# Eight experts on gathered 128-row tiles instead of on every token, in a one-core transformer layer

## The chip, the core and the metric

The program runs on one core of a Trainium2 chip. The metric is the device time of one execution in microseconds: 4480.38 us in the median of three runs (4477.59 to 4487.87). All data are float32.

## The reference

Four sequences of 512 tokens with 256 channels (2048 tokens) pass a block of attention (32 heads, a gated delta rule) and then two feed-forward parts. The change lies in the last of these, a mixture of experts:

```python
base_y = _silu_mul(x @ base_gate_up) @ base_down          # 256 -> 2 x 512 -> 256
probs = softmax(xf @ gate_w)                              # 8 experts
w, idx = top_k(probs, 2);  w = w / w.sum(-1)
comb[n, idx] += w                                         # two nonzero weights per token
for e in range(8):
    out = out + comb[:, e:e + 1] * (_silu_mul(xf @ expert_gate_up[e]) @ expert_down[e])
return out + base_y                                       # and the residual x
```

`_silu_mul(gu)` is silu of the first half of the columns times the second half. Only two experts have a nonzero weight for a token.

## The kernel before

The program is a row of blocks. At the end of each, all engines meet. The first blocks are the norm and the attention; they are the same in both kernels. `feed_forward` then runs these:

- `norm_transpose` (twice, for the two feed-forward parts): VectorE makes normed rows, 128 tokens by 256 channels, in 16 groups; TensorE transposes them; ScalarE writes the result to `zT` (channels on partitions, tokens as columns). The second call adds the residual first, for which SP loads the input rows, 4 x 512 KB, each load waiting for the one before. The rows themselves live in a ring of four.
- `gated_mlps` with the name `f_`: the dense network of 1024 hidden units, done as two networks of 512 (`F // I` passes).
- `route`: TensorE multiplies by `gate_w`; VectorE makes the softmax, finds the best two and writes `comb`, one weight for each token and expert, zero where the expert isn't chosen.
- `gated_mlps` with the name `e_`: nine networks of 512, the base network and the eight experts, each on all 2048 tokens.
- a block that stores `acc` in four transfers of 512 KB.

Within `gated_mlps` a network g goes over four blocks k of 512 tokens. `first_product` takes four chunks m of 128 hidden units; in each, the gate half and the up half are two matmuls (256 channels in two parts) with the weights as the stationary operand and 512 tokens as columns. ScalarE takes silu of the gate half, VectorE multiplies it by the up half into `mid`. `second_product` (L1576) makes 128 tokens by 256 channels from four matmuls on 256 columns, four times, and VectorE adds it to `acc`, times the token's weight for that expert. TensorE does the first product of a block before the second product of the one before. SP loads a network's weights, three transfers of 512 KB, into one of two buffers once the network two before is done with it (L1534, L1537); the first load is issued when the stage starts. The experts run in a hardware loop of four pairs, so semaphore thresholds are computed in registers by instructions of the helper `at` (L67).

The order of the work on each engine is the order in the code; there is no scheduler. Gate halves lie in the PSUM banks PJ, up halves in SC, second products in MI and CH.

Of the kernel before, what the change touches and what calls it, by code (L numbers as in the profile page):

```python
# [38 lines left out]
I = 512  # L39
LN_EPS, RMS_EPS, L2_EPS = 1e-5, 1e-6, 1e-6  # L40
# [4 lines left out]
def shape_constants():  # L45
# [3 lines left out]
    for m in LEVELS[:5]:  # L49
# [7 lines left out]
        "c_ident": np.eye(128, dtype=np.float32),  # L57
        "c_eye": np.tile(np.eye(SUB, dtype=np.float32).reshape(1, SUB * SUB), (64, 1)),
# [1280 lines left out]
def norm_transpose(nc, ident, acc, banks, zT, w_dram, x_dram, layer):  # L1339

    with ExitStack() as ctx:
# [9 lines left out]
        rows = sb("nrows", [128, 4, D])  # L1351
        w = sb("nw", [128, DC])
        x = sb("nx", [128, NT, D])
# [5 lines left out]
        def _(sp):  # L1359
# [5 lines left out]
            else:  # L1365
                sp.dma_start(w[:, :], w_dram.rearrange("(c p) -> p c", p=128), allow_slow_non_contiguous=True).then_inc(loaded, 16)

        @block.vector
        def _(dve):
# [20 lines left out]
            for i in range(NT):  # L1390
                if i >= 4:
                    dve.wait_ge(tr_done, 2 * (i // 4))
                if layer:
                    dve.tensor_scalar(rows[:, i % 4, :], acc[:, i, :], mv[:, i, 0:1], r[:, 2, i:i + 1],
                                      ALU.subtract, ALU.mult).then_inc(rows_ready, 1)
                else:
                    dve.tensor_scalar(rows[:, i % 4, :], acc[:, i, :], r[:, 2, i:i + 1], None, ALU.mult).then_inc(rows_ready, 1)
# [15 lines left out]
        def _(pe):  # L1413
            for i in range(4):
                pe.wait_ge(rows_ready, 4 * i + 4)
                for c in range(DC):
                    if i:
                        pe.wait_ge(z_ready, 2 * (i - 1) + c + 1)
                    for n in range(4):
                        mm = pe.transpose(banks[c][:, 128 * n:128 * n + 128], rows[:, n, 128 * c:128 * c + 128], ident[:, :])  # L1420
# [73 lines left out]
def gated_mlps(nc, name, acc, banks, zT, load_up, load_down, first, pairs, comb):  # L1494


    NB = TOK // 512
    NI = I // 128
    with ExitStack() as ctx:
# [6 lines left out]
        up = sb("up", [128, 2, DC, 2 * I])  # L1506
        down = sb("down", [128, 2, NI, D])
# [3 lines left out]
        up_loaded, down_loaded = [sem("up_loaded0"), sem("up_loaded1")], [sem("down_loaded0"), sem("down_loaded1")]  # L1511
        gate_done, up_done, silu_ready, mid_ready = (sem(n) for n in ("gate_done", "up_done", "silu", "mid_r"))
        down_done, acc_step = sem("down_done"), sem("acc_step")
        passes = first + 2 * pairs
        PG, PU, PD = banks[0:2], banks[2:4], banks[4:6]

        def run(eng, one):

            for g in range(first):
                one(g, g % 2, g // 2)  # L1520
            if pairs:
                with eng.Fori(0, pairs) as i:
                    for j in range(2):
                        one(first + 2 * i + j, (first + j) % 2, i + (first + j) // 2)
# [4 lines left out]
        def _(sp):  # L1529
            def one(g, q):  # L1530
                if not isinstance(g, int) or g >= 2:
# [181 lines left out]
```

## Time and profile before

| | |
|---|---|
| median of three runs | 4480.38 us |
| profiled execution | 4485.05 us |
| its span, first to last instruction | 4483.3 us |
| TensorE busy | 4019.5 us (90%), 54784 matmul instructions |
| VectorE / ScalarE / GpSimd busy | 2980.3 / 2283.3 / 2004.0 us |
| granted TensorE clock, mean | 0.964 |
| DMA | 79.60 MB, mean 18 GB/s |

Stages on the profile's clock: norm and attention to about 3465 us, first `norm_transpose` to 3488, dense network to 3664, second `norm_transpose` to 3700, route to 3723, base and experts to 4475, stores to 4483. A float32 matmul of the program appears as two matmul records, a transpose as one. The end of a matmul record is modelled and overlaps the next one, so distances between starts tell more than lengths. Idle time in brackets is that of the engine just before the row, with what ended it.

### The profile page before, as it was taken

The page shows a single profiled execution, that of the slowest core. Times are in us where ns is not written, and L with a number is a line of the kernel's source. Part 1 is how long each engine was busy: PE and PEld are TensorE (multiplying, and loading weights), DVE is VectorE, ACT ScalarE, POOL GpSimd, SP SyncE. Part 2 cuts the span into 40 slices and gives each one's busy share as a digit, 9 for nine tenths or more (in the row PEclk, how much of TensorE's full clock was granted, in tenths as well). Part 3 has the DMA queues.
Part 4 walks back from the last instruction along what each step waited for, and adds up shares of the span by engine and source line. Part 5 has one row for each costly group of instructions (what it writes and reads, how often), then busy time and mean ns, then how long its engine had stood idle before and what let it go on. Part 6 is the DMA issues. An engine that isn't in the chain of part 4 may idle for free. (4 is left out here: it accounts for less than half of the span.)

```text
span 4483.3 us, 138805 instructions
## 1 busy us (share of the span) xinstructions
PE 4019.5 (90%) x54784; PEld 2715.9 (61%) x54784; DVE 2980.3 (66%) x4666; ACT 2283.3 (51%) x4011; POOL 2004.0 (45%) x3243
## 2 busy tenths in 40 slices
PE   4799989998999999989989998999986878999999
PEld 2566666666666666666666666666664445565555
DVE  3788887887888788878878877888883132222222
ACT  2566666666666666666666666666663111111110
POOL 0556665665665556655666665566662000000000
PEclk8899999999999999999999999999997888999999
DMA  1000010000000000000000000000000001000000
GB/s 32 14 16 16 18 21 15 16 16 16 17 16 16 16 16 16 18 19 18 16 16 15 18 16 16 16 17 17 19 13 5 28 19 38 19 14 23 19 14 19
DMA packets 292776, 79.60 MB, mean 18 GB/s; under 512 B 224736, under 2 KB 286496, under 8 KB 292128
## 3 DMA queue, kind: packets, MB, share of 16 engines
q1 hardware_dynamic: 292128, 70.63, 7.5%
q8 instruction: 446, 7.31, 0.7%
q14 instruction: 202, 1.65, 0.1%
HBM read 55.91 MB, written 14.68 MB: 16 GB/s over the span
## 5 line engine op out<-in xcount | busy, mean ns | idle before, releaser
L1008 DVE SCALAR_TENSOR_TENSOR y<-PJ,par,y 128x509 f32<-128x509 f32 (+2 forms) x1152 | 859.0, 746 | 33.7 <-ACT y L1252 6.6
L472 POOL TENSOR_TENSOR kq<-kq,tot 128x512 f32<-128x512 f32 x384 | 439.3, 1144 | 940.5 <-PE SC L657 692.0
L927 DVE TENSOR_TENSOR kq<-kq,tot 128x1024 f32<-128x1024 f32 x384 | 620.2, 1615 | 60.9 <-PE SC L657 56.5
L1252 ACT ACTIVATE y<-PJ,par 128x512 f32<-128x512 f32 x384 | 263.9, 687 | 553.0 <-PE PJ L614 539.5
L657 PEld LDWEIGHTS SC<-kq 128*32 128x32 f32 x20480 | 372.3, 113 | 226.0 <-issue 173.7
L657 PE MATMUL SC<-kq 128*32 128x128 f32 x20480 | 442.2, 238 | 60.0 <-issue 46.9
L1603 ACT ACTIVATE e_act_g<-PJ 128x512 f32<-128x512 f32 x144 | 86.1, 598 | 648.5 <-PE PJ L1563 648.5
L1619 DVE TENSOR_TENSOR e_mid<-e_act_g,SC 128x512 f32<-128x512 f32 x144 | 99.0, 688 | 396.9 <-PE SC L1563 351.6
L823 PE MATMUL MI<-wop,og 128*128 128x256 f32 x1024 | 274.6, 391 | 38.5 <-POOL og L511 36.2
L498 POOL TENSOR_TENSOR xs<-xs,pr 64x15 f32<-64x15 f32 (+7 forms) x960 | 271.1, 282 | 75.2
L495 POOL TENSOR_TENSOR pr<-lb,xs 64x15 f32<-64x15 f32 (+7 forms) x960 | 250.8, 261 | 79.0 <-DMA lb<-a_dram 3.5
L1563 PE MATMUL PJ<-zT,e_up 128*128 128x512 f32 x576 | 272.5, 596 | 12.7 <-DMA e_up<-in_L_ffn_base_gate_up 12.7
L1563 PE MATMUL SC<-zT,e_up 128*128 128x512 f32 x576 | 271.1, 593 | 0.0
L1133 ACT ACT_TABLE_LOAD x207 | 265.6, 1283 | 3.5
L614 PE MATMUL PJ<-hT,w_q 128*128 128x512 f32 x512 | 248.5, 608 | 8.0 <-DVE y L1008 5.6
L614 PE MATMUL PJ<-hT,w_k 128*128 128x512 f32 x512 | 247.1, 605 | 2.2 <-ACT dec L1236 2.2
L550 POOL TENSOR_TENSOR tot<-tot 128x256 f32<-128x256 f32 (+4 forms) x320 | 237.0, 741 | 25.5
L614 PE MATMUL PJ<-hT,w_v 128*128 128x512 f32 x512 | 241.1, 593 | 3.0 <-DVE y L1008 3.0
L823 PEld LDWEIGHTS MI<-wop,og 128*128 128x128 f32 x1024 | 181.8, 193 | 97.0 <-issue 66.2
L1076 DVE TENSOR_TENSOR acc<-acc,MI 128x512 f32<-128x512 f32 x256 | 175.1, 684 | 42.3 <-PE MI L823 39.0
L950 DVE COPY_PREDICATED comp<-masks,SC 128x512 f32<-128x512 uint32 x192 | 139.2, 725 | 96.0 <-PE SC L657 96.0
L1563 PEld LDWEIGHTS SC<-zT,e_up 128*128 128x128 f32 x576 | 109.8, 191 | 138.6 <-issue 134.8
(203 smaller groups left out, 8408.7 us busy)
## 6 DMA issues: line engine op xcount, KB each, us to landing
xmc<-x_dram SPq DMA_DIRECT2D x128, 64.0 KB, 2.5
e_up<-in_L_ffn_expert_gate_up SPq DMA_DIRECT2D x16, 512.0 KB, 4.6
w_k<-in_L_attn_wk SPq DMA_DIRECT2D x32, 128.0 KB, 3.5
w_q<-in_L_attn_wq SPq DMA_DIRECT2D x32, 128.0 KB, 2.8
w_v<-in_L_attn_wv SPq DMA_DIRECT2D x32, 128.0 KB, 2.5
wo<-in_L_attn_wo SPq DMA_DIRECT2D x32, 128.0 KB, 2.2
a_dram<-c16b SPq DMA_DIRECT2D x64, 64.0 KB, 2.9
lb<-a_dram SPq DMA_DIRECT2D x64, 64.0 KB, 2.1
```

What stands on the lines that cost most here:

```text
L472: pool.tensor_tensor(kv[:, :, 0, :], kv[:, :, 0, :], bc(up, m), ALU.mult).then_inc(kr_step, 1)
L495: pool.tensor_tensor(pr[:, 0:n, 0:j + 1], bc(lb[:, j, j + 1:SUB], j + 1), tiles_bc(xs[:, j, 0:j + 1], n), ALU.mult).then_inc(sub_step, 1)
L498: pool.tensor_tensor(xs[:, j + 1:SUB, 0:j + 1], xs[:, j + 1:SUB, 0:j + 1], pr[:, 0:n, 0:j + 1], ALU.subtract).then_inc(sub_step, 1)
L550: pool.tensor_tensor(dst, two[:, :, 0], two[:, :, 1], ALU.mult).then_inc(tot_step, 1)
L614: mm = pe.matmul(PJ[u][:, :], w_in[x][:, d, :], hT[:, d, S * b:S * b + S], start=(d == 0), stop=(d == DC - 1))
L657: mm = pe.matmul(SC[32 * g:32 * g + 32, o:o + 32 * z], kq[r][:, 2, u, lo:lo + 32], kq[r][:, 0:z, u, lo:lo + 32], start=True, stop=True)
L823: mm = pe.matmul(MI[:, D * n:D * n + D], og[:, q // TPB, tile(q % TPB)], wop[:, :], start=True, stop=True)
L927: dve.tensor_tensor(qv, qv, low.unsqueeze(1).unsqueeze(3).to_broadcast([128, 2, nb, m]), ALU.mult).then_inc(kq_step, 1)
L1008: dve.scalar_tensor_tensor(out=y[u][:, s:], in0=PJ[u][:, 0:S - s], scalar=par[:, TAPS * x + j:TAPS * x + j + 1], in1=y[u][:, s:], op0=ALU. ...
L1133: act.preload_act_table_set(("natural_log_exp_and_others", "silu_and_others", "sigmoid_and_others")[k])
L1252: act.activation(y[u][:, :], PJ[u][:, :], ACT.Copy, scale=par[:, TAPS * x + 3:TAPS * x + 4]).then_inc(tap_ready, 1)
L1563: mm = pe.matmul(bank[m % 2][:, :], up[:, q, c, lo:lo + 128], zT[:, c, 512 * k:512 * k + 512], start=(c == 0), stop=(c == DC - 1))
```

## The change

The experts no longer run on all tokens. In short:

1. The weights of the dense network are issued in the norm ahead of it (`load_weights`). While the dense network runs, SP issues the base network's weights, 13 clears of a buffer `xs_dram` in memory (39 x 128 rows of 256 channels) and all eight experts' weights, which then stay on chip.
2. The second `norm_transpose` keeps all 16 groups of rows. After `route`, a new block `plan` ranks the tokens of each expert: two matmuls with a triangle and a square of ones count, some 40 VectorE operations make for each token its two row numbers in `xs_dram` (each expert's rows begin at a multiple of 128) and its two weights, and for each of the 39 tiles the offset of its expert's weights.
3. The base network runs on token blocks 0 and 1 while GpSimd scatters the rows to `xs_dram`, 32 indirect transfers of 128 rows; the block ends when all have landed.
4. `experts` goes over 39 tiles of 128 rows: load, two transposes, four matmuls on 512 columns (now the rows are stationary and the weights, at an offset read into a register from `which`, are the columns), silu and multiply, four transposes, four matmuls on 256 columns, copy, store to `y_dram`.
5. The base network runs on token blocks 2 and 3 while GpSimd gathers each token's two result rows, 32 indirect transfers; VectorE then adds them to `acc` times their weights (`join`), and SP stores each quarter when it is joined.

NTILE is the number of tiles that is enough for any routing, and all are computed.

```diff
+NTILE = (TOPK * TOK + E * 127) // 128
+NROW = 128 * NTILE
...
-        up = sb("up", [128, 2, DC, 2 * I])
-        down = sb("down", [128, 2, NI, D])
+        up, down = weights
...
+            sync_more(sp)
+        @block.gpsimd
+        def _(pool):
+            pool_more(pool)
...
+def plan(nc, banks, before, count, comb, index, weight, which, plan_loaded):
...
+            done(dve.tensor_scalar(chosen[:, :, :], ce, 0.0, None, ALU.is_gt))
...
+            done(dve.tensor_scalar(which[:, 0, :], npast[:, :], -1.0, 2.0 * DC * I, ALU.add, ALU.mult))
...
+def experts(nc, ident, banks, wu, wd, which, xs_dram, y_dram, loaded, stored):
...
+        XT, MT = banks[4], banks[5]
+        G, U, Y = banks[0:2], banks[2:4], banks[6:8]
...
+            for t in range(RING):
+                load(t)
+            for t in tiles:
+                sp.wait_ge(y_ready, t + 1)
+                sp.dma_start(y_dram[128 * t:128 * t + 128, :], ys[:, t % RING, :]).then_inc(stored[t % RING], 16)
+                load(t + RING)
...
+            def up(t):
...
+                at0 = pe.value_load(which[0:1, 0, t:t + 1], min_val=0, max_val=(E - 1) * DC * 2 * I)
+                pe.wait_ge(x_ready, t + 1)
+                for k, (bank, done, free) in enumerate(((G, gate_done, silu_ready), (U, up_done, mid_ready))):
+                    if t >= 2:
+                        pe.wait_ge(free, t - 1)
+                    for c in range(DC):
+                        mm = pe.matmul(bank[t % 2][:, :], xT[:, t % 2, c, :], fu[:, bass.ds(at0 + (2 * c + k) * I, I)],
+                                       start=(c == 0), stop=(c == DC - 1))
+                    mm.then_inc(done, 1)
...
+            turn_rows(0)
+            turn_rows(1)
+            up(0)
+            for t in tiles:
+                turn_mid(t)
+                up(t + 1)
+                down(t)
+                turn_rows(t + 2)
...
+            for t in tiles:
+                silu(t + 1)
+                out_rows(t)
+                rows(t + 2)
...
+            multiply(0)
+            for t in tiles:
...
+                dve.tensor_copy(mT[:, t % 2, :, :].rearrange("p m n -> p (m n)"), MT[:, :]).then_inc(m_ready, 1)
+                multiply(t + 1)
...
+            def scatter(pool):
+                pool.wait_ge(cleared, 16 * (NTILE // 3))
+                for i in range(NT):
+                    for r in range(2):
+                        pool.indirect_dma_start(xs_dram, bass.IndirectOffsetOnAxis(ap=index[:, r, i:i + 1], axis=0),
+                                                rows[:, i, :], None).then_inc(scattered, 16)
+            def scattered_all(sp):
+                sp.wait_ge(scattered, 16 * 2 * NT)
+            gated_mlps(nc, "b_", acc, banks, zT, base, 1, range(BEFORE), base_loaded, scattered_all, scatter, nothing)
+        experts(nc, ident, banks, wu, wd, which, xs_dram, y_dram, e_loaded, stored)
...
+                        pool.indirect_dma_start(parts[:, i, r, :], None, y_dram,
+                                                bass.IndirectOffsetOnAxis(ap=index[:, r, i:i + 1], axis=0)).then_inc(gathered[i // 4], 16)
...
+                        dve.scalar_tensor_tensor(out=acc[:, i, :], in0=parts[:, i, r, :], scalar=weight[:, r, i:i + 1],
+                                                 in1=acc[:, i, :], op0=ALU.mult, op1=ALU.add).then_inc(joined, 1)
...
+            gated_mlps(nc, "c_", acc, banks, zT, base, 1, range(BEFORE, NB), base_loaded, store, gather, join)
```

The order on TensorE in the expert stage before, in the hardware loop (a block's first product, then a second product; ISA and REGISTER_ALU are register instructions):

```order
L67 ISA [waits e_up_loaded1]
L1563 MATMUL PJ<-zT,e_up 128x512 [waits e_silu]
L1563 MATMUL PJ<-zT,e_up 128x512
L1563 MATMUL SC<-zT,e_up 128x512 [waits e_mid_r]
L1563 MATMUL SC<-zT,e_up 128x512
L67 REGISTER_ALU
...
L1576 MATMUL MI<-e_down,e_mid 128x256 [waits e_acc_step]
L1576 MATMUL MI<-e_down,e_mid 128x256 x7
L67 REGISTER_ALU
L1576 MATMUL CH<-e_down,e_mid 128x256 [waits e_acc_step]
L1576 MATMUL CH<-e_down,e_mid 128x256 x7
```

And now, one tile of `experts`: turn_mid and up, then the end of up and the start of down.

```order
L1808 MATMUL CH<-ident,t_mid 128x128 [waits t_m_ready,t_mid_ready]
L1808 MATMUL CH<-ident,t_mid 128x128 x3
L1793 TENSOR_LOAD which
L1793 ISA x2
L1799 ISA [waits t_silu_ready,t_x_ready]
L1799 MATMUL PJ<-expert_up,t_xT 128x512
...
L1799 ISA [waits t_mid_ready]
L1799 MATMUL SC<-expert_up,t_xT 128x512
...
L1814 TENSOR_LOAD which
L1814 ISA x2
L1819 ISA [waits t_y_ready,t_m_ready]
L1819 MATMUL OB<-expert_down,t_mT 128x256
```

The weights moved from the stationary side to the columns, and two loads of a register (TENSOR_LOAD) and a register instruction ahead of each matmul, some with waits, came between.

On SP before, the second norm's loads and then the expert stage's:

```order
L1363 DMA nx<-in_L_attn_x 128x4x256
L1363 DMA nx<-in_L_attn_x 128x4x256 [waits nloaded1] x3
...
L1534 DMA e_up<-in_L_ffn_base_gate_up 128x2x512 x2
L1537 DMA e_down<-in_L_ffn_base_down 128x4x256
L1534 DMA e_up<-in_L_ffn_expert_gate_up 128x2x512 x2
L1537 DMA e_down<-in_L_ffn_expert_down 128x4x256
L1534 DMA e_up<-in_L_ffn_expert_gate_up 128x2x512 [waits e_up_done]
```

And now, from the dense network's block on (the row x12 and the experts' first set stand for what follows), then the second norm's loads and the wait for the scatters:

```order
L1941 DMA base_up<-in_L_ffn_base_gate_up 128x2x512
L1942 DMA base_up<-in_L_ffn_base_gate_up 128x2x512
L1943 DMA base_down<-in_L_ffn_base_down 128x4x256
L1946 DMA xs_dram<-zero 128x3x256 [waits zero_ready]
L1946 DMA xs_dram<-zero 128x3x256 x12
L1948 DMA expert_up<-in_L_ffn_expert_gate_up 128x2x512
L1949 DMA expert_up<-in_L_ffn_expert_gate_up 128x2x512
L1950 DMA expert_down<-in_L_ffn_expert_down 128x4x256
...
L1368 DMA nx<-in_L_attn_x 128x4x256
L1368 DMA nx<-in_L_attn_x 128x4x256 [waits nloaded1] x3
...
L1504 UNCONDITIONAL_BRANCH [waits scattered]
```

The weights of base and experts moved ahead of the second norm's loads of `nx` (the input rows), with the clears in front of them.

GpSimd had nothing to do in `feed_forward`; its queue there is now:

```order
L1953 MEMSET zero 128x768
L1504 UNCONDITIONAL_BRANCH
L1529 UNCONDITIONAL_BRANCH [waits barrier_Pool_Activation_PE_DVE_SP_gather]
L1970 DMA xs_dram<-rows,index 4992x256 [waits cleared]
L1970 DMA xs_dram<-rows,index 4992x256 x31
L1504 UNCONDITIONAL_BRANCH
L1529 UNCONDITIONAL_BRANCH [waits barrier_Pool_Activation_PE_DVE_SP_gather]
L1988 DMA parts<-y_dram,index 128x256 [waits y_stored2,y_stored3,y_stored1,y_stored0]
L1988 DMA parts<-y_dram,index 128x256 x31
```

The scatters wait for the clears alone, the gathers for the last four stores of `y_dram`.

## Rows read from the trace of the kernel before

**Rows 1.** Windows: length; busy PE, PEld, DVE, ACT, POOL; TensorE clock; DMA share; GB/s.

```profile
3488.20:3664.40 176.20, 168.36 (x512) 98.29 (x512) 34.11 (x64) 20.42 (x33) 0.00 (x0) 0.96 0.05 18
...
3700.00:3723.10 23.10, 13.82 (x64) 13.73 (x64) 6.22 (x59) 1.59 (x2) 0.00 (x0) 0.50 0.01 1
3723.10:4475.20 752.10, 745.54 (x2304) 438.53 (x2304) 162.13 (x288) 87.38 (x145) 0.00 (x0) 0.99 0.06 19
```

**Rows 2.** Timeline, first network: start, length, engine, line, operation, [idle before].

```profile
3488.22 0.89 SPq L1534 DMA_DIRECT2D f_up<-in_L_attn_w  x2
...
3491.09 0.48 SPq L1537 DMA_DIRECT2D f_down<-in_L_attn_w  x1
...
3494.75 3.78 PE L1563 MATMUL PJ<-zT,f_up 128*128 128x512 f32 x4 [7.70 <-DMA f_up<-in_L_attn_w]
...
3525.30 3.62 PE L1576 MATMUL MI<-f_down,f_mid 128*128 128x256 f32 x16
...
3532.20 1.88 PE L1563 MATMUL PJ<-zT,f_up 128*128 128x512 f32 x4
...
3533.92 1.88 PE L1563 MATMUL SC<-zT,f_up 128*128 128x512 f32 x4
...
3545.94 3.62 PE L1576 MATMUL MI<-f_down,f_mid 128*128 128x256 f32 x16
...
3664.40 4.34 SPq L1363 DMA_DIRECT2D nx<-in_L_attn_x  x2
```

**Rows 3.** Timeline, route and start of the expert stage.

```profile
3715.65 0.29 DVE L1463 TENSOR_REDUCE mx<-PJ 128x16 f32<-128x128 f32 x1 [18.72 <-PE PJ L1452]
3715.97 0.29 DVE L1465 TENSOR_TENSOR lg<-PJ,mx 128x128 f32<-128x128 f32 x1
...
3716.96 0.26 DVE L1470 RECIPROCAL mx<-mx 128x16 f32<-128x16 f32 x1
...
3722.57 0.07 DVE L1490 MEMSET comb<- 128x16 f32 x1
3723.14 0.88 SPq L1534 DMA_DIRECT2D e_up<-in_L_ffn_base_gate_up  x2
...
3728.34 3.78 PE L1563 MATMUL PJ<-zT,e_up 128*128 128x512 f32 x4 [12.73 <-DMA e_up<-in_L_ffn_base_gate_up]
```

**Rows 4.** DMA issues (count, KB each, us to landing), then a GpSimd group of the page.

```profile
xmc<-x_dram SPq DMA_DIRECT2D x128, 64.0 KB, 2.5
...
f_down<-in_L_attn_w SPq DMA_DIRECT2D x2, 512.0 KB, 8.1
...
gw<-in_L_ffn_gate_w SPq DMA_DIRECT2D x1, 8.0 KB, 1.7
...
L498 POOL TENSOR_TENSOR xs<-xs,pr 64x15 f32<-64x15 f32 (+7 forms) x960 | 271.1, 282 | 75.2
```

**Rows 5.** Timeline, attention: transposes, a ScalarE copy, a hand-over from VectorE to TensorE.

```profile
3399.85 0.60 PE L696 MATMUL MI<-ident,kq 128*128 128x128 f32 x4
...
3402.58 0.38 ACT L1164 ACTIVATE yn<-CH 128x256 f32<-128x256 f32 x1
...
3439.45 0.43 DVE L1043 TENSOR_TENSOR Ws<-CH,bsc 128x256 f32<-128x256 f32 x1 [0.80 <-PE CH L763]
...
3440.11 0.61 PE L782 MATMUL OB<-Bm,Ws 128*128 128x128 f32 x4
```

**Rows 6.** Costliest groups of the page, expert stage.

```profile
L1603 ACT ACTIVATE e_act_g<-PJ 128x512 f32<-128x512 f32 x144 | 86.1, 598 | 648.5 <-PE PJ L1563 648.5
L1619 DVE TENSOR_TENSOR e_mid<-e_act_g,SC 128x512 f32<-128x512 f32 x144 | 99.0, 688 | 396.9 <-PE SC L1563 351.6
```

**Rows 7.** Timeline of the end, and the landing of the output stores.

```profile
4473.92 0.88 DVE L1633 SCALAR_TENSOR_TENSOR acc<-CH,comb,acc 128x256 f32<-128x256 f32 x2 [2.58 <-PE CH L1576]
4475.28 3.38 SPq L1689 DMA_DIRECT2D out<-acc  x4
...
DMA to landing us min/median/max: 3.0/4.6/5.5
```

More of the change, by code:

```diff
@@ L39 @@
 I = 512
+TOPK = 2
+NTILE = (TOPK * TOK + E * 127) // 128
+NROW = 128 * NTILE
 LN_EPS, RMS_EPS, L2_EPS = 1e-5, 1e-6, 1e-6
@@ L57, in shape_constants @@
         "c_ident": np.eye(128, dtype=np.float32),
+        "c_before": np.concatenate([np.triu(np.ones((128, 128)), 1), np.ones((128, 128))], 1).astype(np.float32),
+        "c_count": np.tile(np.concatenate([128 * np.arange(NT), np.arange(NTILE)])[None], (128, 1)).astype(np.float32),
         "c_eye": np.tile(np.eye(SUB, dtype=np.float32).reshape(1, SUB * SUB), (64, 1)),
@@ L1491, in _, with gated_mlps @@
             dve.wait_ge(step, 11 + 2 * NT)
-def gated_mlps(nc, name, acc, banks, zT, load_up, load_down, first, pairs, comb):
-    NB = TOK // 512
+def gated_mlps(nc, name, acc, banks, zT, weights, passes, blocks, resident, sync_more, pool_more, vector_more):
+    K0, NB = blocks[0], len(blocks)
     NI = I // 128
@@ L1529, in _ @@
         def _(sp):
[L1530 to L1547 removed]
+            sync_more(sp)
+        @block.gpsimd
+        def _(pool):
+            pool_more(pool)
         @block.tensor
@@ new lines, in feed_forward, with sb, sem @@
+def feed_forward(nc, t, ident, acc, banks, out):
+    NB = TOK // 512
+    PASSES = F // I
+    BEFORE = 2
+    RING = 4
+    NI = I // 128
+    with ExitStack() as ctx:
+        def sb(name, shape, dt=F32):
+            return ctx.enter_context(nc.sbuf_tensor(name, shape, dt))
+        def sem(name):
+            return ctx.enter_context(nc.semaphore(name))
+        xs_dram = nc.dram_tensor("xs_dram", (NROW, D), F32).ap()
+        y_dram = nc.dram_tensor("y_dram", (NROW, D), F32).ap()
+        zT = sb("zT", [128, DC, TOK])
+        comb = sb("comb", [128, 1 + E, NT])
+        before, count = sb("before", [128, 256]), sb("count", [128, NT + NTILE])
+        index = sb("index", [128, 2, NT], U32)
+        weight = sb("weight", [128, 2, NT])
+        which = sb("which", [1, 2, NTILE], mybir.dt.int32)
+        base = sb("base_up", [128, 1, DC, 2 * I]), sb("base_down", [128, 1, NI, D])
+        wu, wd = sb("expert_up", [128, E, DC, 2 * I]), sb("expert_down", [128, E, NI, D])
+        zero = sb("zero", [128, 3, D])
+        f_loaded = [(sem(f"f_up_loaded{g}"), sem(f"f_down_loaded{g}")) for g in range(PASSES)]
+        base_loaded = [(sem("base_up_loaded"), sem("base_down_loaded"))]
+        e_loaded = sem("e_up_loaded"), sem("e_down_loaded")
+        plan_loaded, zero_ready, cleared, scattered = sem("plan_loaded"), sem("zero_ready"), sem("cleared"), sem("scattered")
+        stored = [sem(f"y_stored{r}") for r in range(RING)]
+        gathered = [sem(f"gathered{r}") for r in range(NB)]
+        joined, written = sem("joined"), sem("written")
@@ new lines, in feed_forward @@
+        with ExitStack() as second:
+            rows = second.enter_context(nc.sbuf_tensor("rows16", [128, NT, D], F32))
+            norm_transpose(nc, ident, acc, banks, zT, None, t["L0_attn_x"], True, rows, nothing)
+            route(nc, banks, zT, t["L0_ffn_gate_w"], comb)
+            plan(nc, banks, before, count, comb, index, weight, which, plan_loaded)
+            def scatter(pool):
+                pool.wait_ge(cleared, 16 * (NTILE // 3))
+                for i in range(NT):
+                    for r in range(2):
+                        pool.indirect_dma_start(xs_dram, bass.IndirectOffsetOnAxis(ap=index[:, r, i:i + 1], axis=0),
[3 more added lines that the diff above has]
+            gated_mlps(nc, "b_", acc, banks, zT, base, 1, range(BEFORE), base_loaded, scattered_all, scatter, nothing)
```

314 lines of the change are left out of this document (252 added, 62 removed).

## The prediction

> **What bounds the kernel now.** I read the windows by stage first. The attention ends near 3465 us and no line of it is changed, so only the last 1018 us matter. There TensorE is the bound: in the expert stage (3723.1 to 4475.2) it is busy 745.54 of 752.1 us at clock 0.99, with 2304 matmul instructions, while VectorE does 162 us and ScalarE 87 us [rows 1]. The timeline then gives the unit. From one second product to the second product of the next 512-token block, 3525.30 to 3545.94, pass 20.64 us; four instructions on 512 columns take 1.72 us (3532.20 to 3533.92), so 0.43 us each, and one matmul of the program is two of them (0.86 us) [rows 2]. A block is 16 matmuls on 512 columns (13.76 us) and 16 on 256 columns (6.88 us): together 20.64. The stage is 9 networks x 4 blocks x 20.64 = 743 us. It is work, not waiting, and eight ninths of it are experts.
>
> The stages' ends I read next. The wait for weights at a stage's start is 3488.22 to 3494.75 in the first network and 3723.14 to 3728.34 in the second [rows 2, 3]. The route stands at clock 0.50 (1.2 of 2.4 GHz), TensorE being busy 13.8 of 23.1 us with columns of 8 [rows 1]. After such a stretch the first matmuls run at the lower of the two levels: 3494.75 to 3525.30 is 30.55 us for 32 matmuls that take 27.5 us at 0.86; a cold start costs 3.05 us. From the first matmul of the first network to the next stage's first instruction (3664.40) are 169.65 us for 8 blocks (165.1), so 4.5 us lie around the blocks: 3.05 cold, 1.5 for the last additions and the barrier.
>
> **The change part by part.**
>
> *First network.* Its weights are now issued in the norm before it, so the 6.5 us wait goes; 0.3 us of issue stays: **-6.2 us**. Behind them the queue now carries 13 clears of 384 KB, 24 expert loads and 3 base loads of 512 KB: 5.1 + 14.2 = 19.3 MB. Next on that queue are the x rows of the second norm. Six loads (3.1 MB) issued from 3488.22 on landed about 3491.09 + 8.1, so in 11 us [rows 2, 4]: 286 GB/s, and the 19.3 MB take some 68 us of the 168 us stage. I cost them at nothing; at half that rate they still fit. If they did not, each 3 MB would add 11 us to the norm.
>
> *Plan.* 39 VectorE operations in a chain, and two matmuls. The route's rows stand 0.32 us apart on 128 columns (3715.65, 3715.97) and a reciprocal on 16 columns takes 0.26 [rows 3]. 22 large ones at 0.32 and 17 small ones at 0.22 are 10.8 us; matmul and its semaphore 0.7; one more block entry about 0.5, as between the last row of the route, 3722.57, and 3723.14. **+12 us**, all on the path, since TensorE waits. Bounds 9 and 16.
>
> *Base network, first half.* Its wait for weights goes: **-4.9**. Then 2 x 20.64 + 4.5 = 45.8 us to the next stage. Beside it GpSimd issues 32 scatters of 128 rows, and the stage ends only when all have landed. No row shows an indirect transfer. An ordinary issue is 0.48 us on SP [rows 2], and a 64 KB transfer lands in 2.5 us [rows 4]; so one costs 0.45 to 2.5 us of GpSimd's time, and more than that by rival D. I take 1.3: an issue, 0.48, and some three operations of the smallest size that GpSimd shows, 0.28 each [rows 4], for turning the list of rows into addresses. 32 x 1.3 + 2 = 43.6 us: hidden under 45.8, just. Above 1.37 us apiece every tenth costs 3.2 us. The end at 2.5 is rival A.
>
> *Expert tiles.* NTILE = (4096 + 1016) // 128 = 39 tiles, always all of them. A tile has 4 matmuls on 512 columns (3.44 us), 4 on 256 (1.72) and 6 transposes; four of those took 0.60 with a tail of some 0.2, so 0.11 each [rows 5], 0.65 in all. Pure work **5.81 us**, x39 = 227 against 8 x 4 x 20.64 = 660. The tokens' columns are now the weights' columns, so no matmul gets narrower. What is new is a loop over engines. up(t+1) waits for x_ready of tile t+1; ScalarE copies that tile only after the output copy of tile t-1, which needs down(t-1). From the end of down(t-1): result seen by ScalarE after some 0.25 (assumed), two 256-column copies at 0.38 (0.76) [rows 5], and from an operand written to a matmul begun 0.23 (3439.45 + 0.43 to 3440.11) [rows 5], with a register instruction between that carries the wait, 0.2: some 1.45 us. Six transposes cover 0.65 of it, **0.8 us** stays open. Other waits are covered: silu and multiply, 0.60 and 0.69 [rows 6], beside down, turn_rows and the second half of up; the mid copy beside up(t+1), 3.44 us. The register arithmetic costs nothing by itself: the old loop has such instructions between its matmuls and TensorE was busy 745.54 of the 747 us after its first matmul [rows 1]. No row shows the two register loads from SBUF. They lie behind matmuls issued ahead; at nothing a tile is 6.6, and I take 0.1 more: **6.7 us** a tile. Bounds: 5.8 (all covered) and 10.0 (both loads seen in full, each at the 1.7 us in which the smallest transfer near them lands [rows 4]); I stay near the lower one, since up to 3.44 us of matmuls stand ahead of a load. Entry: first tile's load 2.5 [rows 4], transposes and copy 1.7, 4.5 with the issue; cold start 3.05 taken whole; exit 1.5. 39 x 6.7 + 9 = **270.3 us**.
>
> A page has a price for such a load: by the Trainium skill, "DMA: Bandwidth & Descriptors", section "Latency and other measured facts", a tensor_load has a floor of about 600 ns. No run here shows it yet; seen in full twice a tile that would be 6.6 + 1.2 = 7.8 us a tile, 43 us more in all than the 6.7 forecast.
>
> *Base network, second half.* 0.5 + 41.3 + 1.6: VectorE is free at 43.4. The gathers start 2.5 us in (last y store), 32 x 1.3 + 2 more: 46.1, beside it. Then 32 joins in a chain, at 0.44 (two such operations take 0.88 [rows 7]) plus 0.04 for the semaphore between them: 15.4 us, ending at 58.8. The last store of 512 KB: 0.5 + 3.5 (the four landed in 3.0 to 5.5 [rows 7]): **62.8 us**. Before, the end was 4475.28 to 4483.3, 8.0 us.
>
> **Sum** on the trace's own clock: first base matmul 3728.34 - 6.2 + 12 - 4.9 = 3729.2. Plus 45.8 = 3775.0; plus 270.3 = 4045.3; plus 62.8 = 4108.1 span. The profiled execution is 1.75 above its span, so 4110; its 4485.05 lies 4.7 above the median of the runs, 4480.38. Forecast for the median: **4106 us**, 374 less.
>
> **The rivals.**
>
> *A. Indirect transfers are slow*, as if each ran alone. For it: a 64 KB transfer takes 2.5 us to land [rows 4], and each is 128 separate rows. Against: SP's issues overlap their landings. At 2.5 us, landing included, the first half lasts 80 instead of 45.8 (+34) and the gathers end at 82.5, the last eight joins at 86.3, the stage at 90.3 instead of 62.8 (+27.5): **4168**. The Trainium skill ("DMA: Bandwidth & Descriptors", section "Anatomy of one DMA — SWDGE (gpsimd) path") fits 2.0 us plus the bytes by 436 GB/s to a transfer issued by GpSimd, an estimate of 2.3 us for 128 KB; one after the other these would give 4155 us.
>
> *B. TensorE is drained by a register load*: the one ahead of the up matmuls, where only transposes stand in front, is seen in full at 1.7 us, 8.3 a tile. For it: nothing in the rows shows a sequencer that has to fetch before it can issue, and such cuts are new. Against: the transposes are issued while the down matmuls still run. 39 x 1.6 = +62: **4168**. With both loads in full, 10.0 a tile, 4235.
>
> *C. The loop over engines is fully covered*, if TensorE's own queue takes up the wait: 5.8 a tile, -35: **4071**.
>
> *D. Slower than before*: GpSimd makes each of the 4096 row addresses one by one, both ways. The 64 transfers are hidden up to about 1.4 us; the 374 us are gone when 64 (c - 1.4) = 374, from c = 7.2 us, 56 ns a row. For it: GpSimd's work was never of this kind in the trace. Against: it would have to be 15 times an SP issue. At 8 us: **4530**.
>
> **Chances.** Forecast as worked (4085 to 4140) 0.52; A 0.17; B 0.15; C 0.10; D 0.02; the rest, 0.04, are mixtures of A and B up to 4240. Range 4068 to 4190 leaves out D, the mixtures and the high side of A and B; the likeliest case's own range is 4085 to 4140. A difference under 0.2%, 9 us, is what this measurement can't tell from no change; every case but D is over thirty times that. Faster 0.97, same 0.01, slower 0.02.
>
> **What would show it.** First network's first matmul within 0.5 us of its stage's start; x rows of the second norm landing in under 5 us each. GpSimd's scatter train ending before the base matmuls (A: after them). In the tile stage TensorE idle about 0.8 us a tile ahead of the up matmuls, released by ScalarE's x copy; B shows idle time ahead of both up and down, put down to issue; C none. The end in the chain of waits: VectorE's joins, then one store. The forecast is wrong if a tile takes over 7.5 or under 6.0 us, or if the scatters last over 50 us.

## The result, and the profile after

The changed kernel takes **4083.34 us** in the median of four runs (4077.16 to 4086.06), the kernel before 4478.99 beside it: 0.911 of it, 95% interval 0.9095 to 0.9128. The forecast was 4106, 23 more; the own range of the likeliest case began at 4085, the whole range at 4068. The profiled execution took 4084.16, its span is 4082.0.

Windows of the changed kernel by stage (length; busy PE, PEld, DVE, ACT, POOL; TensorE clock; DMA share; GB/s): dense network, second norm, route, plan, base first half, tiles, base second half with the joins. Before, the last stretch was one line of 752.10 us [rows 1].

```profile
3491.70:3661.20 169.50, 167.24 (x512) 97.97 (x512) 34.11 (x64) 20.90 (x34) 0.74 (x1) 0.99 0.34 115
3661.20:3690.00 28.80, 6.25 (x32) 5.05 (x32) 19.17 (x66) 5.69 (x10) 0.00 (x0) 0.59 0.24 73
3690.00:3711.50 21.50, 12.06 (x64) 11.97 (x64) 6.16 (x59) 1.97 (x3) 0.00 (x0) 0.60 0.01 1
3711.50:3722.70 11.20, 1.19 (x4) 0.93 (x4) 8.30 (x41) 0.00 (x0) 0.00 (x0) 0.50 0.00 1
3722.70:3768.40 45.70, 44.38 (x128) 25.32 (x128) 8.54 (x16) 6.06 (x9) 30.93 (x32) 0.94 0.27 92
3768.40:4021.50 253.10, 239.89 (x858) 143.96 (x858) 53.80 (x78) 49.28 (x117) 0.00 (x0) 0.99 0.13 41
4021.50:4082.00 60.50, 41.52 (x128) 24.24 (x128) 22.73 (x48) 4.78 (x8) 30.30 (x32) 0.87 0.36 107
```

Base, tiles and base again, with the stores, last 359 us together, where base, experts and stores took 760. TensorE's busy time in the tiles is 239.9 us where the eight experts had 8 x 4 x 20.64 = 660. That is where the gain lies.

Its timeline from the first norm to the plan (start, length, engine, line, operation, [idle time of the engine before it, and what ended it]), where rows 2 and 3 were:

```profile
3471.26 0.37 SPq L1371 DMA_DIRECT2D nw<-in_L_attn_norm_w  x1
...
3492.67 3.75 PE L1547 MATMUL PJ<-zT,f_up 128*128 128x512 f32 x4 [1.21 <-PEq L1346]
3496.22 2.01 PE L1547 MATMUL SC<-zT,f_up 128*128 128x512 f32 x4
...
3661.20 11.70 SPq L1368 DMA_DIRECT2D nx<-in_L_attn_x  x4
...
3681.67 5.26 DVE L1400 TENSOR_SCALAR rows<-acc,nmv,nr 128x256 f32<-128x256 f32 x16
...
3692.47 12.06 PE L1458 MATMUL PJ<-gw,zT 128*128 128x8 f32 x64 [2.78 <-DMA gw<-in_L_ffn_gate_w]
...
3712.11 0.23 DVE L1676 TENSOR_SCALAR p_chosen<-comb 128x128 f32<-128x128 f32 x1 [0.55 <-PEq L1432]
...
3722.11 0.18 DVE L1729 TENSOR_TENSOR weight<-weight,p_row 128x16 f32<-128x16 f32 x1
```

The wait for `f_up` is gone: 1.21 us of idle time at the block's border instead of 7.70. All 16 groups of rows of the second norm are now made in one piece; the prediction did not reckon with that row.

The base network's first half beside the scatters, and the first tiles:

```profile
3722.82 3.75 PE L1547 MATMUL PJ<-zT,base_up 128*128 128x512 f32 x4 [9.14 <-PEq L1633]
...
3723.54 1.17 POOL L1970 DMA_INDIRECT xs_dram<-rows,index  x1 [230.17 <-POOLq L1633]
...
3762.95 0.96 POOL L1970 DMA_INDIRECT xs_dram<-rows,index  x1 [0.30 <-issue]
...
3768.47 1.90 SPq L1763 DMA_DIRECT2D t_xs<-xs_dram  x4
...
3786.44 1.98 PE L1799 MATMUL PJ<-expert_up,t_xT 128*128 x4 [0.18 <-ACT t_xT L1840]
...
3789.97 1.89 PE L1819 MATMUL OB<-expert_down,t_mT 128*128 x8
3791.70 0.38 PE L1784 MATMUL MI<-ident,t_xs 128*128 128x128 f32 x2
3791.90 0.38 ACT L1855 ACTIVATE t_ys<-OB 128x256 f32<-128x256 f32 x1 [2.85 <-PE OB L1819]
3791.91 0.60 PE L1808 MATMUL CH<-ident,t_mid 128*128 128x128 f32 x4
3792.18 0.38 ACT L1840 ACTIVATE t_xT<-MI 128x256 f32<-128x256 f32 x1
3792.69 1.98 PE L1799 MATMUL PJ<-expert_up,t_xT 128*128 x4 [0.17 <-ACT t_xT L1840]
```

The scatters are 0.96 us busy and 0.30 of issue each, so 1.26 apart, the first and the last at 3723.54 and 3762.95. In the tiles the chain reads from down to up: down (3789.97), the output copy `t_ys` (3791.90), the copy `t_xT` of the next rows (3792.18), then up (3792.69), released by it. Up to up of the next tile is 6.25 us (3786.44 to 3792.69).

The end, where rows 7 were, and the landings (KB each, median us):

```profile
4063.90 14.76 DVE L1998 SCALAR_TENSOR_TENSOR acc<-parts,weight,acc 128x256 f32<-128x256 f32 x32
...
nx<-in_L_attn_x SPq DMA_DIRECT2D x4, 512.0 KB, 3.8
...
xs_dram<-rows,index POOLq DMA_INDIRECT x32, 2.4
```

VectorE ends with 32 joins that wait for nothing, 0.46 us each; one store follows.

Stage by stage, in microseconds from the first instruction of the first norm (3466.86 before, 3471.26 after):

| stage | before | forecast | after | forecast less after |
|---|---|---|---|---|
| first norm and dense network, to the `nx` loads | 197.5 | 191.3 | 189.9 | 1.4 |
| second norm, route, plan, to the first base matmul | 63.9 | 71.0 | 61.6 | 9.4 |
| base, first half | | 45.8 | 45.7 | 0.1 |
| tiles, to the first matmul behind them | | 270.3 | 253.1 | 17.2 |
| base, second half, joins, store | | 62.8 | 60.4 | 2.4 |

They miss by 30.5 together; the attention, of which no line is changed, was 4.4 us longer in this execution and took that much off, which is chance. So the span was 26.1 under its forecast. The 9.4 of the second row is also in part chance: in twelve profiles of this code, this one and eleven from the experiments, the stage lasted 61.6 to 65.5 us, and here it was the shortest.

### The profile page after: what moved, and what is told of

Its sections match the earlier page's. It is cut to its first block and busy times, and to the rows that moved or that the text cites. A ratio compares the mean times of both kernels' runs of the same rounds, so it can differ in the third digit from the quotient of the medians.

```text
span 4082.0 us, 136347 instructions
## 1 busy us (share of the span) xinstructions
PE 3602.4 (88%) x53598; PEld 2470.4 (61%) x53598; DVE 2911.0 (71%) x4559; ACT 2255.5 (55%) x4000; POOL 2061.3 (50%) x3308
## 5 line engine op out<-in xcount | busy, mean ns | idle before, releaser
L1081 DVE TENSOR_TENSOR acc<-acc,MI 128x512 f32<-128x512 f32 x256 | 175.3, 685 | 42.3 <-PE MI L828 39.0
L783 PE MATMUL CH<-Ws,kh 128*128 128x128 f32 x768 | 130.5, 293 | 62.2 <-DVE Ws L1048 62.2
L524 POOL TENSOR_TENSOR og<-og,q 128x1024 f32<-128x1024 f32 x64 | 150.6, 2353 | 47.2 <-ACT og L1207 42.5
L787 PE MATMUL OB<-Bm,Ws 128*128 128x128 f32 x1024 | 162.0, 281 | 9.5 <-DVE Ws L1048 7.4
L910 DVE TENSOR_TENSOR kq<-kq,dec 128x2048 f32<-128x2048 f32 x64 | 148.2, 2316 | 30.2 <-issue 16.6
L945 DVE TENSOR_TENSOR comp<-SC,first 128x512 f32<-128x512 f32 x64 | 44.3, 692 | 171.9 <-PE SC L662 171.9
```

Of the source, the lines that this page charges most:

```text
L1081: dve.tensor_tensor(a, a, MI[:, :], ALU.add).then_inc(acc_step, 1)
```

## The experiments

Where an experiment is one execution its total says little: the attention, the same in all of them, ended between 3441.8 and 3471.3 us in the profiles. I compare stages. The twelve profiles that I refer to below are two of the changed kernel and ten of variants of it; each stage is counted where the variant left it alone.

**1. What made the second norm shorter.** The kernel before, with 16 rows kept and nothing else of the change:

```diff
-        rows = sb("nrows", [128, 4, D])
+        kept = NT if layer else 4
+        rows = sb("nrows", [128, kept, D])
...
-                if i >= 4:
-                    dve.wait_ge(tr_done, 2 * (i // 4))
+                if i >= kept:
+                    dve.wait_ge(tr_done, 2 * ((i - kept) // 4 + 1))
```

> The kernel before, with one edit: the second norm keeps all 16 groups of rows instead of a ring of four, so VectorE never waits for a transpose. Theory (the ring caused the part of the gain that the prediction missed): second norm and route together, first load of the input rows to the first load of the expert stage, fall from 58.7 us to about 51, as in the changed kernel (50.4), with the 16 row operations in one piece of 5.3 us; the median falls by 7 to 8 us. Rival (the stage got shorter since TensorE stood at its higher clock for another reason, such as the work ahead of it): it stays at 58 to 59 and the four groups of row operations keep their waits of about 2 us.

4458.53 us against 4469.33 on the same chip. Timeline of the kernel before, the four groups of rows (the last three alike), then of the experiment:

```profile
3685.21 1.38 DVE L1394 TENSOR_SCALAR nrows<-acc,nmv,nr 128x256 f32<-128x256 f32 x4
3688.66 1.38 DVE L1394 TENSOR_SCALAR nrows<-acc,nmv,nr 128x256 f32<-128x256 f32 x4 [2.06 <-PE PJ L1420]
```

```profile
3666.24 5.26 DVE L1395 TENSOR_SCALAR nrows<-acc,nmv,nr 128x256 f32<-128x256 f32 x16
...
3676.99 12.19 PE L1453 MATMUL PJ<-gw,zT 128*128 128x8 f32 x64 [2.79 <-DMA gw<-in_L_ffn_gate_w]
```

With a ring of four VectorE waits 2.06 us for the transposes, three times. Without, norm and route last 51.4 us (3645.35 to 3696.71, the first load of the stage behind) instead of 58.7, 5.7 of it in the norm (`nx` to the `gw` load 29.9 instead of 35.6, and 29.6 in the changed kernel). The ring alone is the cause of these 5.7 us. The rest, 1.6 us, lies in the 64 gate matmuls, of which below.

**2. What a register load costs.** Each tile uses expert t // 5 with fixed offsets, so other experts than the routing asks for:

```diff
-                at0 = pe.value_load(which[0:1, 0, t:t + 1], min_val=0, max_val=(E - 1) * DC * 2 * I)
+                at0 = (t // 5) * DC * 2 * I
```

> The changed kernel without the 78 register loads of the tile stage: tile t takes the weights of expert t // 5, an offset known when the program is built, so the tiles are not the routed experts' and only the time counts. The waits then stand on the matmuls themselves. Theory (the loads lie behind matmuls that were issued ahead, and a tile is work plus the two ScalarE copies): a tile stays at 6.25 us or falls by less than 0.1, the stage by under 4 us. Rival (a load, or a wait carried by a register instruction, costs part of the 0.44 us a tile that is not work): a tile falls to 5.85 to 6.1, the stage by 6 to 16 us.

**3.** And two more loads, unused, beside each of the two:

```diff
+                for _ in range(2):
+                    pe.value_load(which[0:1, 0, t:t + 1], min_val=0, max_val=(E - 1) * DC * 2 * I)
```

> The changed kernel with each of the 78 register loads of the tile stage done three times. Theory (hidden): unless a load takes over half a microsecond, a tile stays within 0.3 us of 6.25. Rival (each load is seen in full on TensorE): four more loads a tile, at 0.6 us or more each, make a tile 8.6 us or longer, the stage 94 us or more longer. In between, the difference over four gives what a load costs once the cover is used up.

Timeline without any load, up to up of the next tile, then with four more:

```profile
3761.63 1.95 PE L1799 MATMUL PJ<-expert_up,t_xT 128*128 128x512 f32 x4
...
3767.82 1.96 PE L1799 MATMUL PJ<-expert_up,t_xT 128*128 128x512 f32 x4
```

```profile
3763.44 1.98 PE L1801 MATMUL PJ<-expert_up,t_xT 128*128 x4 [0.60 <-ACT t_xT L1844]
...
3769.18 0.38 ACT L1844 ACTIVATE t_xT<-MI 128x256 f32<-128x256 f32 x1
...
3770.21 1.98 PE L1801 MATMUL PJ<-expert_up,t_xT 128*128 x4 [0.69 <-ACT t_xT L1844]
```

Without loads this tile is 6.19 us, 0.06 less than with them, and the stage (first tile load to first gather) 3.7 us shorter, 0.10 a tile: nearly hidden, as the theory had it. Four more make the stage 19.7 us longer, 0.5 a tile or 0.12 for each added load, over the theory's bound of 0.3; the added idle time stands before up. The profile has the loads themselves, as instructions of TensorE's sequencer, the part that issues its instructions. In the changed kernel, the one ahead of up, then the one ahead of down (ns, min/median/max):

```profile
L1793 PEldq TENSOR_LOAD <-which x39: 296/301/495, 3772.4 to 4009.9; - x39
L1814 PEldq TENSOR_LOAD <-which x39: 299/417/448, 3780.6 to 4016.2; - x39
```

With the register instructions behind it, a load stands 0.65 us ahead of the next one where three follow each other (3767.98 and 3768.63 in register_load_x3). By the Trainium skill, "DMA: Bandwidth & Descriptors", section "Latency and other measured facts", a tensor_load has a floor of about 600 ns; four in full would be 2.4 us a tile, an estimate from that figure. The trace agrees with it by the 0.65 us from load to load; the load alone, 0.30 us at its shortest, is under it, and a tile grows by a fifth of the 2.4.

The cover can be read from the same rows. The sequencer comes to the load ahead of up when `mid` is ready, since the transposes of `mid` stand in front and wait for it: at 3790.97 in the changed kernel. It is through at 3791.56, 1.0 us before the end of the copy `t_xT` (3792.56), for which up waits anyway. Three loads go from 3767.98 to 3769.95, and that copy ends at 3769.56: there the loads hold up back, though the bracket names the copy. Rival B, 8.3 us a tile, is refuted.

**4. The open time before up.** TensorE turns the rows of tile t+2 right behind the transposes of `mid`, and ScalarE copies them ahead of silu, so neither waits for down:

```diff
                 turn_mid(t)
+                turn_rows(t + 2)
                 up(t + 1)
                 down(t)
-                turn_rows(t + 2)
...
             for t in tiles:
+                rows(t + 2)
                 silu(t + 1)
                 out_rows(t)
-                rows(t + 2)
```

> The changed kernel with the tile loop reordered: TensorE transposes the rows of tile t+2 ahead of up(t+1), not after down(t), and ScalarE copies them first, ahead of silu(t+1) and the output copy of tile t. Nothing is added. Theory (the 0.36 us ahead of up is ScalarE's copy chain after down): that wait goes, a tile falls from 6.25 to 5.8 to 5.95 us, the stage by 12 to 17 us. Rival (the time lies in the register load or in matmuls that start late after a change of kind): a tile stays at 6.15 to 6.25 and the first matmul of up still starts 0.78 us after the first transpose of mid.

4051.09 us. Its timeline:

```profile
3768.69 0.60 PE L1808 MATMUL CH<-ident,t_mid 128*128 128x128 f32 x4
3768.89 0.38 ACT L1855 ACTIVATE t_ys<-OB 128x256 f32<-128x256 f32 x1 [2.85 <-PE OB L1819]
3769.13 0.38 PE L1784 MATMUL MI<-ident,t_xs 128*128 128x128 f32 x2
3769.35 1.88 PE L1799 MATMUL PJ<-expert_up,t_xT 128*128 x4
...
3775.16 1.88 PE L1799 MATMUL PJ<-expert_up,t_xT 128*128 x4
```

No idle time before up; a tile is 5.81 us, which is the pure work of the forecast. First tile load to first gather is 238.3 us instead of 254.9: 16.6 less, 0.43 a tile.

Later, changed kernel and this order were timed again, five runs each, on one chip:

> The changed kernel itself, unaltered, on the same chip as the two beside it, to say how much of their difference is the edit and how much is the execution. Theory (the stages repeat, except that the route lasts 33 or 36 us by when TensorE's granted clock falls, and the attention varies by a few us): 4083 us within 10, 0.911 of the kernel before, tile stage 253 us within 1, first gather to the end 58.6 within 1. Rival (chips differ by more than that in the new stages): tile stage or end off by over 3 us.

> The order of the experiment rows_early again, timed in rounds beside the changed kernel. Theory (the wait before up is all that the tile lost, 0.43 us x 39 = 16.6 us): 16 to 18 us less than the changed kernel on the same chip, 4066 if that is at 4083, ratio 0.4% lower. Rival (its 4051 came in part from the execution and in part from the edit, and the edit's part is the larger: TensorE's clock in the last stage also rises when no gap stands in the tiles): 25 us or more less.

The changed kernel: 4078.7 us (4076.3 to 4079.7), 0.9104 of before (0.9092 to 0.9117), tiles to first gather 255.7, first gather to the end 58.6. With the rows early: 4056.8 us (4050.6 to 4062.9), 0.906 (0.9044 to 0.9075), 239.5 in the tiles. The medians differ by 21.9, between the two expectations; in the profiles the tiles give 16.2, and from the first norm to the end it is 15.6 (613.3 and 597.7). The profiled executions differ by 28.2, and the other 12.6 lie ahead of the first norm, in code that both share. So some 16 us are the edit's; where the other 6 of the medians come from stays open.

**5. The transfers by list.** The base network's first half cut to one block of tokens, the second given three (`BEFORE = 1`), which leaves the scatters little to hide under:

> The changed kernel with one block of 512 tokens of the base network beside the scatters and three beside the gathers, instead of two and two. Theory (the 32 scatters are a train of 1.27 us each whatever runs beside, 41.5 us and 2.4 to land, and in the changed kernel they are hidden by 1.7 us): the first base stage goes from 45.7 to 44 us, not to 25, TensorE idle for some 19 us at its end; the last stage grows by 20.6; the whole is 18.5 to 20 us longer. Rival (the train is stretched by the work beside it, VectorE's above all): the scatters come closer together once base is done, under 1.2 us apart, and the stage takes under 42 us.

```profile
3755.34 0.96 POOL L1970 DMA_INDIRECT xs_dram<-rows,index  x1 [0.30 <-issue]
3759.34 1.76 SPq L1763 DMA_DIRECT2D t_xs<-xs_dram  x4
3761.33 0.69 PE L1784 MATMUL MI<-ident,t_xs 128*128 128x128 f32 x2 [21.19 <-DMA t_xs<-xs_dram]
```

Timeline of that kernel: the scatters are still 1.26 us apart, with TensorE and VectorE idle beside them, so it isn't their work that spaces them. The first base stage lasts 44.15 us, TensorE waiting 21.19 of them (44 and 19 were expected); the last stage, from the first gather, is 20.6 us longer, and all from the first base matmul on is 19.4 longer. The whole takes 4096.01. The next stage starts 4.0 us after the last issue. In the changed kernel that point is 3762.95 + 4.0 = 3766.95, and the next stage started at 3768.47: the cover was only 1.5 us thick. In the second profile of the changed kernel, where TensorE was at its higher clock sooner (its second row of matmuls lasted 1.88 us instead of 2.98), the base stage took 44.25 us and the next began 4.1 us after the last issue: 0.1 us of cover was left.

**6. The weights ahead of time.** `load_weights` moved back from the norm into the dense network's block:

> The changed kernel with the dense network's weights issued at the start of its own stage, ahead of the rest, as in the kernel before, not in the norm. Theory (the wait of 6.5 us at the stage's start comes back and nothing else): first instruction of the norm to first matmul of the dense network goes from 20.5 to 27 us, and the second norm's loads still land in under 5 us each. Rival (the prefetch was hidden cost: the 19 MB behind it delay something): some later stage gets shorter, or the norm itself.

Its timeline:

```profile
3481.60 3.78 PE L1547 MATMUL PJ<-zT,f_up 128*128 128x512 f32 x4 [7.93 <-DMA f_up<-in_L_attn_w]
3485.17 3.00 PE L1547 MATMUL SC<-zT,f_up 128*128 128x512 f32 x4
```

The wait is back, and first norm to `nx` loads is 197.7 us (3453.48 to 3651.15) against 189.9 in the changed kernel and 197.5 before. Of these 7.7 us 6.7 are waiting. The other 1.0 is the row behind the first one, 2.01 us in the changed kernel and 3.00 here, where the engine stood longer at its lower level, 1.2 GHz (granted clock over both rows 0.65 and 0.55). The length of the gap ahead doesn't decide that, as the timeline of register_load_x3 shows:

```profile
3463.21 3.75 PE L1547 MATMUL PJ<-zT,f_up 128*128 128x512 f32 x4 [1.21 <-PEq L1346]
3466.76 2.96 PE L1547 MATMUL SC<-zT,f_up 128*128 128x512 f32 x4
```

In the eleven profiles with the short gap, 1.21 us, that row took 2.01 to 2.96 us; after the long one, 7.56 to 7.93 us, it took 3.10 (before), 2.23 (before_ring16) and 3.00. So prefetching is worth 6.7 us, and the stage lasts 189.9 to 190.9 us with it. The `nx` rows land in 3.7 to 3.9 us here, in 3.7 to 4.0 in the changed kernel, and in 3.7 to 4.1 before, where nothing was queued ahead of them: the 19.3 MB hold nothing up.

**7. The joins.** The 16 joins of the first two blocks are done beside the second half of the base network (`vector_mid` is called behind the last block's multiplies), 16 at the end:

```diff
                     multiply(g, k)
+                    if vector_mid is not None and k == NB - 1:
+                        vector_mid(dve)
                     if k:
                         add(g, k - 1)
```

> The changed kernel with VectorE adding the gathered rows of token tiles 0 to 7, whose base part was done before the experts, after the second block's multiplications of the last base stage, and not after all of its additions. Theory (at the end the bound is VectorE's chain of 32 joins, which starts only when the base network is done): 16 of the 32 joins, 7.4 us, go beside TensorE; from the stage's first matmul to the end pass 53.5 to 55.5 us instead of 60.4, the difference being that some additions come late and hold TensorE for 1 to 2 us. Rival (the gathers or the stores are the bound at the end): it stays within 1 us of 60.4.

4060.05 us. First gather to the end: 53.6 us instead of 58.6. Its timeline:

```profile
4030.92 7.42 DVE L2006 SCALAR_TENSOR_TENSOR acc<-parts,weight,acc 128x256 f32<-128x256 f32 x16
...
4039.15 3.69 PE L1560 MATMUL MI<-base_down,c_mid 128*128 128x256 f32 x16 [2.04 <-DVE acc L1613]
```

16 joins, 7.4 us, leave the end of the chain, but the stage gets only 5.0 shorter: VectorE makes no additions meanwhile, and TensorE waits 2.04 us for a bank. Both orders together, once and then again:

> The changed kernel with both reorderings: rows transposed and copied early in the tile loop, and the first half of the joins beside the last base stage. Theory: the two gains lie in different stages and add up, 16.6 us of the tile stage and 5 to 7 us of the end: 22 to 24 us less than the changed kernel, about 4060 us in the median where the changed kernel has 4083, a ratio to the kernel before of 0.905 to 0.907. Rival (a saving in one stage is given back by the next, such as gathers that then wait for stores): under 18 us less.

> The kernel both_orders, unaltered, on the same chip as joins_in_three, so that the two orders of the joins are told apart by more than one execution. Theory (16 joins in one piece hold TensorE for 2.04 us whatever the execution; what follows it at 5.38 or 3.69 us is the granted clock): idle time of 2.0 us released by acc, first gather to the end 53.3 to 55.5, its time 1 to 4 us over joins_in_three. Rival (the hold is an accident of one execution): no such idle time, first gather to the end under 52.

4054.10 us, 0.9065 of before (0.905 to 0.908); and 4055.33, 0.9067 (0.9054 to 0.9079). First gather to the end 55.3 both times: the wait was 2.04 and 2.03 us, and the 16 matmuls behind it took 5.38 us instead of the 3.69 of join_early (timeline of both_orders):

```profile
4027.28 5.38 PE L1560 MATMUL MI<-base_down,c_mid 128*128 128x256 f32 x16 [2.04 <-DVE acc L1613]
```

The granted clock over them was 0.67, and 1.00 in join_early behind a gap of the same length, so what makes it fall stays open. The gains, 16.1 us in the tiles and 3.4 at the end, are 19.5 together, under the 22 to 24 that were expected. Then 8 joins ahead of the first block's additions, 8 behind them:

> rows_early, and the 32 joins cut in three: 8 when the second block's multiplies are done, 8 after the additions of the first block, 16 at the end, in place of 16 in one piece in the middle (both_orders). Theory (the end is bound by VectorE's chain of joins; 16 joins in one piece, 7.4 us, held TensorE for 2.04 us because no additions were made meanwhile, and 8 last 3.7 us, as long as the second product that TensorE does beside them): no idle time over 0.3 us on TensorE released by acc in the last stage; first gather to the end of the span 51.5 us (changed kernel 58.6, join_early 53.6, both_orders 55.3); against the kernel before 0.904 to 0.906. Rival (what held TensorE there was not the joins but the gathers, which go on until 38 us into the stage): the first 8 joins wait for a gather instead, TensorE still waits 2 us, first gather to the end stays at 53.6 to 55.3.

```profile
4024.13 3.76 DVE L2008 SCALAR_TENSOR_TENSOR acc<-parts,weight,acc 128x256 f32<-128x256 f32 x8
...
4030.16 3.62 PE L1560 MATMUL MI<-base_down,c_mid 128*128 128x256 f32 x16
```

Eight joins last 3.76 us, about as long as one second product, and TensorE does not wait (timeline of this kernel). First gather to the end is 51.3 us, forecast 51.5, and first norm to the end 591.3. Its time is 4051.04 (4044.2 to 4059.5), 0.906 of before (0.9043 to 0.9076), beside 4055.33 for both_orders on the same chip: the stage is 4.0 us shorter in the profiles, which the whole time, with ranges that overlap, does not prove. By the stages it is the best version (591.3 us against 597.7 in the second profile with the rows early and 593.0 in that of both_orders); the ratios, 0.906 for the rows early alone and 0.906 here, don't tell them apart. Both are some 0.5% under the changed kernel.

## Why the prediction was right, and where it missed

*First network.* Forecast 6.2 less, measured 7.6. The wait was sized rightly (6.5 less to the first matmul); the other 1.1 is the row behind the first one, 2.01 against 3.10 us, which changes with the execution (experiment 6). The queue behind it cost nothing, as costed: it was done some 67 us into the stage, at 3560, where 68 were reckoned. In its first 30 us it ran at 324 GB/s:

```profile
3492.67:3523.20 30.53, 30.53 (x70) 13.99 (x71) 5.50 (x8) 6.03 (x9) 0.70 (x1) 0.94 0.99 324
```

*The kept rows.* **The step that failed is one that the sum didn't have.** The change list says that the second norm keeps 16 groups, and I read it as what the scatters need. It also takes away three waits of VectorE for TensorE, on the path since TensorE has nothing else to do there. That is 6.0 of the 9.4 us in that stage: from the `nx` loads to the `gw` load 29.6 us instead of 35.6, with 29.4 to 30.0 in all twelve profiles of this code, and experiment 1 shows the cause. The trace of before had the rows. 1.9 more are luck: the gate matmuls took 12.06 us instead of 13.82, and `gw` came 0.1 sooner, but in eight of the twelve profiles they took 13.82, as before.

*Plan.* From the last row of the route to the first base matmul are 11.3 us (3711.56 to 3722.82), where the forecast comes to 12.8: the 12, and 0.8 left of what stood there before. The plan's own chain lasts 10.2 us (3712.11 to 3722.29) and was put at 11.5; that is most of the 1.5.

*Base, first half.* 45.65 against 45.8, the scatters hidden, 1.26 against 1.3 us each. This number was a guess between 0.45 and 2.5 and came out well by luck; the reasoning, an issue and three small operations, is not shown by it. Rival A fails: a scatter lands after 2.4 us, but the next is issued after 1.26, so they overlap. By the Trainium skill, "DMA: Bandwidth & Descriptors", section "Anatomy of one DMA — SWDGE (gpsimd) path", a transfer of this size takes some 2.3 us, an estimate from the fit given there. The trace agrees for the landing, and not with one after the other.

*Tiles.* **6.25 us against 6.7: the term that was mis-sized**, 39 x 0.45 is 17.6, the whole miss of 17.2; entry and exit (9.3) are as forecast (9.05). The mechanism is the one named, ScalarE's chain of two copies, and experiment 4 removes it alone. From the row behind down (3791.70) to up (3792.69) are 0.99 us, forecast 1.45: the result is seen after 0.20 (0.25), the copies stand 0.28 apart and the second lasts 0.38, 0.66 together (0.76), and from its end to up are 0.13, where I had 0.23 and 0.2 more for a register instruction, which the profile shows with 0.04. The profile shows only 0.17 us of idle time, though taking the chain away saves 0.43, because the last transposes' row ends with a tail that counts as busy: from the first transpose to the end of that row are 0.81 us, but in experiment 4 the same six stand only 0.66 ahead of up (3768.69 to 3769.35). 0.99 less 0.66 are 0.33 us, and the first four up matmuls last 1.88 instead of 1.98, which makes 0.43. The register loads were put at 0.1 and cost 0.06 to 0.10.

*Base, second half.* VectorE free after 42.3 (43.4), joins 14.8 (15.4), last store 3.3 (4.0): each a little under, 2.4 together.

*Where it came out.* 4083.34 lies within the whole range, but 1.7 us below the 4085 at which the likeliest case's own range began. By chance, the longer attention hid 4.4 us of the miss, and the quicker gate matmuls added some 2. Two slips of the prediction bear on nothing: its last steps give 4105.2 and not 4106, and its case at 4235 lies 27 times 9 us away, not over thirty.

*Rivals.* A, B and D did not occur. C, the loop fully covered, did not occur either, but experiment 4 shows that it was one order of instructions away, and its 5.8 us a tile is what came.

## What to carry to other kernels

Walk through every buffer that a change enlarges and ask which wait it ends, even where it is enlarged for another purpose. In a loop over tiles, put an engine's copy for a later tile ahead of work that waits for this tile; here two lines moved gave 0.43 us a tile, more than twice the idle time that the profile showed. Work that fills in beside a matmul chain should come in pieces no longer than the chain's own step between two hand-overs: 3.8 us were free, and 7.4 cost a wait of 2.0, with a fall of the clock behind it in two of three profiles.

## What the runs showed of the hardware

A load of a register from the chip's memory takes 0.30 to 0.50 us of TensorE's sequencer, and 0.65 from one to the next with the register instructions between. Where the sequencer got through them before the operand of the next matmul was ready, two of them cost a tile 0.06 to 0.10 us (experiments 2 and 3).

The 64 gate matmuls, of 8 columns each, do not last the same from one execution to the next. Windows over them in two profiles of one kernel, the order rows_early (first the earlier, then the later run):

```profile
3673.89:3696.00 22.11, 12.32 (x64) 12.22 (x64) 6.43 (x61) 1.59 (x2) 0.00 (x0) 0.58 0.01 1
```

```profile
3671.55:3694.00 22.45, 13.82 (x64) 13.73 (x64) 4.76 (x52) 1.59 (x2) 0.00 (x0) 0.51 0.01 1
```

At a granted clock of 0.58 they took 12.32 us, at 0.51 13.82; the changed kernel had 12.06 and, again, 13.40. From the `gw` load to the first scatter are 32.7 to 36.5 us, the same code each time. Two things differ: the clock in these matmuls, worth up to 1.8 us, and the landing of the 8 KB of `gw`, which took 1.6 to 3.7 us (2.0 and 3.2 in the two profiles above). The norm just ahead stood at a granted clock of 0.59 or 0.60 in all twelve, so it doesn't decide the first; what does stays open, and so does the second. So over 3 us of a single profile of this stage are chance, and the 58.7 against 51.4 us of experiment 1 is sure only for its 5.7 us ahead of the `gw` load.

Indirect transfers of 128 rows kept a median distance of 1.25 to 1.27 us from one to the next in all twelve profiles, for scatter and gather, with TensorE busy or idle beside them. The first two scatters stood 1.5 apart. Single gathers stood up to 1.44 apart only where joins and stores ran beside them.
